# Attention with a gated mixture of experts: the layer norm of the queries' x moved from ScalarE to VectorE

## What was changed

ScalarE no longer writes `xn`. VectorE writes it, with one `tensor_scalar` (times the reciprocal deviation, plus the offset), at the end of step t for batch t+4, where ScalarE wrote it near the beginning of step t for batch t+3. Batches 0 to 3 are normalised by VectorE ahead of the pipeline, between the operations of the first statistics. The waits on the statistics (`norm_ready`) go with it. In the settled steps `xn` still has two buffers, and VectorE waits for the transpose of the batch before it.

```diff
@@ ScalarE, in step
-                if batch(t + 3):
-                    if isinstance(t, int) and t == -3:
-                        act.wait_ge(norm_ready[0], 1)
-                    after(act, ct_done, t + 2)
-                    b = bass.ds(t + 3, 1)
-                    act.activation(xn[:, q, :], x_all[:, b, :].rearrange("p o d -> p (o d)"), ACT.Identity,
-                                   scale=rstd1[:, b], bias=offset1[:, b]).then_inc(xn_ready, 1)
@@ ScalarE, in extra
-                if t == 0:
-                    act.wait_ge(norm_ready[1], 1)
-                if t == 4:
-                    act.wait_ge(norm_ready[2], 1)
-                if t == FILL * UNROLL - 1:
-                    act.wait_ge(norm_ready[3], 1)
@@ VectorE
+            def normal_x(u, q):
+
+                b = bass.ds(u, 1)
+                after(dve, ct_done, u - 1)
+                dve.tensor_scalar(xn[:, q, :], x_all[:, b, :].rearrange("p o d -> p (o d)"), rstd1[:, b], offset1[:, b],
+                                  ALU.mult, ALU.add).then_inc(xn_ready, 1)
+
@@ VectorE, ahead of the pipeline
             offsets(0, 5)
+            dve.wait_ge(norm_ready[0], 1)
+            for u in range(2):
+                normal_x(u, u)
             dve.wait_ge(x_in[1], 16)
...
             root_guess(1)
+            normal_x(2, 0)
             dve.wait_ge(x_in[2], 16)
...
-            for k in range(2):
-                root_better(1, k, one_stats)
+            root_better(1, 0, one_stats)
+            normal_x(3, 1)
+            root_better(1, 1, one_stats)
             root_better(1, 2)
             offsets(1, 13)
+            dve.wait_ge(norm_ready[1], 1)
@@ VectorE, at the end of extra
+                if t == NORM_CUTS[2] - 4:
+                    dve.wait_ge(norm_ready[2], 1)
+                if t == FILL * UNROLL - 1:
+                    dve.wait_ge(norm_ready[3], 1)
+                if t >= 0 and batch(t + 4):
+                    normal_x(t + 4, t % 2)
+
             def early_stats(i, j):
                 token_stats2(i * UNROLL + j - 3)
                 late_stats(i * UNROLL + j + 36)
-
-            steps(dve, step, extra, early=early_stats)
+                normal_x(i * UNROLL + j + 4, j % 2)
+
+            def late_normal(i, j):
+                dve.wait_ge(norm_ready[4], 1)
+                normal_x(i * UNROLL + j + 4, j % 2)
+
+            steps(dve, step, extra, early=early_stats, late=late_normal)
```

## The computation

```python
x = x + tanh(g_xattn[0]) * xattn(layernorm(x), ctx, ctx, fside, mask, wq, bq, wk, bk, wv, bv, wo, bo)
x = x + tanh(g_ffn[0]) * ffn(layernorm(x), expert_sel, keys, values)

def layernorm(x, eps=1e-05):
    m, v = mean(x, -1), var(x, -1)
    return (x - m) / sqrt(v + eps)

def xattn(query, key_in, value, group_prob, mask, ...):
    q, k, v = split_heads(query @ wq + bq), split_heads(key_in @ wk + bk), split_heads(value @ wv + bv)
    logits = q @ k.T / sqrt(8) + (1 - mask) * -1e9
    attn = softmax(logits) * group_prob
    return merge_heads(attn @ v) @ wo + bo
```

## Baseline

| | us |
|---|---|
| median of 3 runs | 740.07 (738.74 to 741.19) |
| the profiled execution, its own time | 741.89 |
| its span in the profile | 740.1 |
| TensorE busy in the span | 702.7 (95%) |
| VectorE busy | 599.4 (81%) |
| GpSimd busy | 585.9 (79%) |
| ScalarE busy | 539.8 (73%) |

### One profiled run, no edit

The page is one execution under the profiler, slowest core; times in us unless marked ns, Lnnn a source line. Parts: engine busy times, 40 slices in busy tenths (PEclk is TensorE's granted clock), DMA queues, the critical chain, the costliest instruction groups (busy, mean ns, idle before and its releaser), DMA issues.

```text
span 740.1 us, 22331 instructions
## 1 busy us (share of the span) xinstructions
PE 702.7 (95%) x5988; PEld 429.1 (58%) x5988; DVE 599.4 (81%) x1546; ACT 539.8 (73%) x1930; POOL 585.9 (79%) x873
## 2 busy tenths in 40 slices
PE   6898999998999999999669998999999999999997
PEld 4566777776677777776424443444444444444443
DVE  6999999998899999999658897766677766677753
ACT  5798999999899999999536544555555565555553
POOL 2668988889988888887648877878878888888885
PEclk9999999999999999999969999999999999999999
DMA  9422222222222222222087878888889988889983
GB/s 347 153 62 53 69 69 65 72 60 68 60 65 67 66 64 72 63 67 56 3 208 184 187 180 196 200 193 203 202 201 226 213 201 193 201 201 217 231 195 89
DMA packets 69680, 102.17 MB, mean 138 GB/s; under 512 B 16896, under 2 KB 52096, under 8 KB 69120
## 3 DMA queue, kind: packets, MB, share of 16 engines
q1 hardware_dynamic: 68624, 96.99, 54.2%
q10 hardware_dynamic: 1008, 4.59, 1.5%
HBM read 96.31 MB, written 5.24 MB: 137 GB/s over the span
## 4 chain that ended last, share of the span: by engine, by line
PE 71%; ACT 12%; DVE 6%; issue 5%; POOL 3%; DMA 2%; ACTq 0%; POOLq 0%; DVEq 0%; SPq 0%
PE ps L525 7%; PE ps L526 7%; PE ps L527 7%; PE ps L541 7%; PE ps L543 7%; PE ps L542 7%; ACT soft L626 6%; PE ps L439 4%; PE ps L363 3%; PE ps L418 3%; PE ps L396 3%; PE ps L409 3%; PE ps L375 3%; DMA mask_in<-in_mask 2%; ACT xn L639 1%
## 5 line engine op out<-in xcount | busy, mean ns | idle before, releaser
L1183 POOL TENSOR_TENSOR hid_lo<-hid,hid_hi 128x512 f16<-128x512 f32 x256 | 293.1, 1159 | 76.0 <-ACT hid_hi L701 64.2
L701 ACT CAST hid_hi<-hid 128x512 f16<-128x512 f32 x256 | 156.6, 617 | 164.0 <-DVE hid L1018 163.8
L1018 DVE SCALAR_TENSOR_TENSOR hid<-ps,gates_wide 128x512 f32<-128x512 f32 x256 | 175.8, 688 | 103.6 <-PE ps L527 69.3
L626 ACT ACTIVATE soft<-ps,negmax 128x77 f32<-128x77 f32 x512 | 171.3, 421 | 11.2 <-DVE negmax L874 11.0
L626 ACT ACTIVATION_READ_ACCUMULATOR soft<-ps,negmax 128x1 f32 x512 | 145.9, 302 | 0.0
L1132 POOL TENSOR_TENSOR wmain<-soft,prob_g 128x512 f32<-128x512 f32 x64 | 76.0, 1187 | 48.1 <-ACT soft L626 48.1
L525 PE MATMUL ps<-x_hi,keys_hi 128*128 128x512 f16 x256 | 98.9, 386 | 0.0
L526 PE MATMUL ps<-x_lo,keys_hi 128*128 128x512 f16 x256 | 98.7, 385 | 0.0
L527 PE MATMUL ps<-x_hi,keys_lo 128*128 128x512 f16 x256 | 98.5, 385 | 0.0
L541 PE MATMUL ps<-hid_hi,values_hi 128*128 128x512 f16 x256 | 97.5, 381 | 0.7 <-ACT hid_hi L701 0.4
L542 PE MATMUL ps<-hid_hi,values_lo 128*128 128x512 f16 x256 | 97.5, 381 | 0.0
(11 more groups left out here) (156 smaller groups left out, 1553.4 us busy)
## 6 DMA issues: line engine op xcount, KB each, us to landing
gates_wide<-gates_dram SPq DMA_DIRECT2D x256, 256.0 KB, 7.6
mask_in<-in_mask SPq DMA_DIRECT2D x64, 128.0 KB, 2.1
ctxT<-in_ctx SPq DMA_DIRECT2D x64, 102.5 KB, 2.0
probT<-in_fsideT SPq DMA_DIRECT2D x64, 64.0 KB, 2.0
out<-keys_raw SPq DMA_DIRECT2D x16, 256.0 KB, 7.9
prob_g<-in_fside SPq DMA_DIRECT2D x64, 38.5 KB, 1.8
x_all<-in_x SPq DMA_DIRECT2D x1, 1280.0 KB, 15.6
keys_raw<-in_keys ACTq DMA_DIRECT2D x1, 1024.0 KB, 11.0
```

What stands on the lines that cost most here:

```text
L626: v = act.activation(soft[:, p, h * KEYS:(h + 1) * KEYS], ps[:, bank_lg[r], (h - 4 * r) * KEYS:(h - 4 * r + 1) * KEYS], ACT.Exp, bias=negm ...
L701: act.copy(hid_hi[:, f % RING, :], hid[:, f % LAG, :]).then_inc(hhi_ready, 1)
L1018: dve.scalar_tensor_tensor(hid[:, f % LAG, :], ps[:, bank_u[f % UP], :], 0.0, gates_wide[:, f, :], ALU.max, ALU.mult).then_inc(hid_ready, 1)
L1183: pool.tensor_tensor(hid_lo[:, f % RING, :], hid[:, f % LAG, :], hid_hi[:, f % RING, :], ALU.subtract).then_inc(hlo_ready, 1)
```

## Timing with the edit

Run time went up by 1.8%.

| | before | after |
|---|---|---|
| median of 4 runs each, us | 740.08 (738.74 to 741.19) | 753.86 (750.82 to 754.92) |
| the profiled execution, its own time, us | 741.89 | 750.82 |
| its span, us | 740.1 | 749.0 |
| VectorE busy, us | 599.4 | 624.4 |
| ScalarE busy, us | 539.8 | 524.4 |

The kernel is slower: the ratio is 1.0175, 95% interval 1.0149 to 1.02.

The account below looks back on a forecast made before the run. The prediction took late steps as bound by TensorE, held up by ScalarE, and earlier ones by VectorE. Its terms, 2.6 + 1.8 - 4.0, made 0.4 us slower: 740.5 us, range 736 to 745.

Parts of the forecast that it names:

- ScalarE leads a settled step and holds TensorE up by 0.15 us: Settled attention steps: TensorE waits on ScalarE's qT copy before transposing soft, 0.15 us of a step of about 5.15 us.
- The new operation costs VectorE 0.20 us: VectorE's added normalisation in each step, over 128x128 values, priced as the statistics of the same x: 0.20 us.
- a late step gets 0.12 us shorter, 4.0 us in all: Steps 28 to 60: at most 0.15 us a step gained, counted as 0.12 because VectorE is nearly full; 4.0 us saved.
- Steps 12 to 27 lose 2.6 us: First loop: VectorE, busy 30.77 of 31 us with two statistics per step, lengthens 16 steps by about 0.16 us each.
- Steps 3 to 11 lose 1.8 us, the start nothing: Early attention: VectorE ends the chain in most steps, nine times 0.20 us; the start waits for loads, counted as nothing.
- The prediction's own rival: Late steps: VectorE, waiting for TensorE's logits, has no room; only 4.4 us or more paid, 745 us; slower over 0.3%: 0.33.

## Afterwards

### Why the prediction was wrong

The main cause: at the end of VectorE's step in both loops, GpSimd's product of 1.19 us is under way, and the new VectorE operation does not get done beside it. In the second loop it held VectorE for 0.66 to 0.85 us a step, until the product's end, in place of 0.25 us. With the operation moved to a moment at which GpSimd is idle, and nothing else changed, a step of the second loop fell from 5.35 to 5.00 us and the kernel took 740.66 us in place of 753.86; the kernel before, timed again beside it, took 741.87.

Point by point:

- *ScalarE leads a settled step and holds TensorE up by 0.15 us, ahead of the transposes of soft.* Right. With the normalisation left out of the steps altogether, a step of the second loop took 5.00 us where before took 5.15, the stretch with these transposes 0.66 us where it took 0.80, and the kernel 735.88 us against 741.87.
- *The new operation costs VectorE 0.20 us, like the statistics of the same x.* This step failed. The price was taken from another operation on the same x, as if what GpSimd does at that moment played no part. For the statistics it plays none: in the kernel before, 56 of them ran wholly inside GpSimd's product and took 0.19 to 0.22 us. The new operation takes 0.25 us alone; next to GpSimd's product it takes what is left of the product, here 0.66 to 0.85 us in the second loop.
- *So a late step gets 0.12 us shorter, 4.0 us in all.* It got 0.17 us longer: +4.86 us over 28 steps. This is the term that turned the sum, by 9 us. Without the hold it comes out: with the operation moved away from the product, the second loop took 4.1 us less than before. The wait also closed a loop of engines that the sum did not have. From the end of one product to the end of the next, in one late step: VectorE's sums 0.71 us (218.98 to 219.69), its first maximum and the start of ScalarE's exponentials 0.57 us (to 220.26), the exponentials and the start of GpSimd's product 2.84 us (to 223.10), the product 1.18 us (to 224.28), and with it VectorE's operation: 5.30 us. Three late steps in four have this length (5.30 to 5.32 us); in the fourth the hold is 0.83 to 0.84 us, and the step takes 5.47 to 5.50. Before the change VectorE's sums did not wait for that product: in the kernel before they began at 222.42, in the middle of a product that ran from 221.86 to 223.05.
- *Steps 12 to 27 lose 2.6 us, since VectorE is full there by its statistics.* Near in size, 2.87 us, but by terms that cancel. With the normalisation left out of the steps these 16 took 2.1 us less than before (5.03 us each): VectorE, though busy for 30.77 of 31 us, was not what set the 5.15 us, and ScalarE's relief, which the prediction left out here, counts. VectorE's operation, away from the product, then costs 3.9 us (5.27 us a step), and the wait for the product another 1.1.
- *Steps 3 to 11 lose 1.8 us, the start nothing.* Near: 1.95 us, and 0.63 us up to step 3. The 1.21 us behind step 60 are in no term of the prediction.
- *The prediction's own rival: VectorE has no room late either, 745 us.* The sign was right, the reason was not. VectorE had the room for 0.25 us: with the operation moved, it fitted into a step of 5.00 us. 745 us counted a gain that fails to come; what came was a loss on top.

So the forecast, no change that can be told, fits the kernel with the operation moved: the second loop gained 4.1 us, steps 3 to 27 lost 3.3, and its time is 0.9987 of that of before (0.9974 to 1.0001). It does not fit the change as made, since one term, the price of the new operation at its place, took no account of GpSimd.

That one engine's operation waits for another's with no semaphore between them is what the Trainium skill describes in "SBUF — State Buffer", section "Who interferes with whom": VectorE's second pair of SBUF ports is GpSimd's as well, a `tensor_scalar` from SBUF to SBUF can take both under conditions on its operands, and whichever of the two starts first has the pair for its whole instruction, while the other stands still. The trace agrees in the late steps, where the new operation let VectorE go at 218.98 and 224.28, within 0.01 us of the product's end, and where cutting the product in four cut the hold to 0.31 us in most steps. With the product in four, one step goes beyond the rule: at the start of the second loop VectorE did not get in at the end of the instruction but stood still for 4.38 us, over eleven GpSimd instructions, until GpSimd had none left. That a port is what they contend for is the page's statement; the runs show only that this operation does not let VectorE go before the product ends, and that the statistics and oT do.

What stays open: why the first two late steps took 5.01 and 5.03 us before the loop settled at 5.35, and why the new operation was once held for 4.38 us. The 2.9 us by which the experts' stretch was shorter in the recording of after, and perhaps part of the 1.21 us behind step 60, go with TensorE's granted clock. Its mean behind step 60 was 0.97 before and 0.92 after, in the experts' first 32 us or so 0.76 and 0.81, and from 80 to 90 us into the experts 0.83 and 1.00. Why the low clock fell differently no run shows.

### What to carry to other kernels

An operation moved to another engine is priced by where it lands: look in the timeline at what GpSimd does at that moment, and price a VectorE `tensor_scalar` between SBUF tiles at least at the rest of GpSimd's running instruction, until a run shows otherwise. A price read from another kind of operation does not carry over: the statistics of the same x had run beside that product without a delay. Moving it by three instructions in VectorE's own program, to where GpSimd idles, was here worth 13 us. An operation that waits in this way can also tie engines into a loop that no semaphore shows, so a small added wait may set the length of every step.

### What the runs showed of the hardware

- The same VectorE operation over 128x128 f32 values held its engine for 0.25 us with GpSimd idle, for 0.66 to 0.85 us beside a product of 1.19 us on GpSimd, and, with the product in four instructions, once for 4.38 us while GpSimd ran without a gap. Each of the 48 times that it began beside the product in one instruction it let go within 0.01 us of the product's end.
- Other VectorE operations show no such holds beside the same product: the statistics of x, from SBUF to SBUF, took 0.19 to 0.22 us in 56 cases wholly inside it, and oT, with one input in PSUM, 0.19 us at 217.95.
- GpSimd's product took 1.19 us in one instruction and 1.61 us in four.
